# Output projection: its last ten token tiles placed between the first positions of the feed forward

## The edit

Only the first six projection tiles stand alone. The other ten are placed between positions 0 to 24 of the feed forward, one after positions 1, 3, 6, 8 and so on to 23. For these ten, ScalarE copies the product from PSUM to a staging tile (ST0, ST1), and GpSimd adds it to the residual in SBUF. The first three input tiles of the feed forward are read from where the residual sums leave them in SBUF, not loaded back from DRAM, and their transposes follow tiles 3, 4 and 5; the fourth and fifth are loaded during the projection, after the stores of tiles 5 and 8. The four loads of W2T are issued after the stores of tiles 9, 11, 13 and 15. The barrier is split: each engine reports that it has passed, SyncE waits for all of them and for the stores, clears the semaphores and reports; TensorE waits for that report at position 49, ScalarE at 34, VectorE at 35. The memory layout moves so that no tile of the first positions lies over one that the projection still reads: HS is filled in the order HSG, OPR is stored by groups of tokens, and f_y takes the PSUM of s0 and s1. GpSimd's weight casts at the end of the first feed forward get waits of their own for the memory that they overwrite.

The diff, cut to its core (the second block's calls differ from the first's only in the stage's letter, its semaphores and the barrier numbers):

```diff
+HSG = (0, 4, 1, 5, 2, 6, 3, 7, 8, 9, 10, 11)
...
+
+
+def opr_at(c, gr):
+
...
+
+
+def mixed():
+
+    for j in range(6):
+        yield "tile", j
+    for p in range(MIXPOS):
+        yield "pos", p
+        if p in MIXTILES:
+            yield "tile", MIXTILES[p]
 
 
...
-    v.wait_ge(S["ldx%d" % b], 16 * (j // 2 + 1))
+    if j >= 3:
+        v.wait_ge(S["ldx%d" % b], 16 * ((j - 1) // 2))
+        x, x0 = XIN, b * D
+    else:
+        v.drain()
+        x, x0 = g["AXIN"], j * D
...
             s.wait_ge(S["stx%d" % (j - 2)], 16)
+            if j < 5:
+                s.wait_ge(SF["xn"], j - 1)
             oload(j + 6)
...
+        if j in W2_AT:
+            q = W2_AT.index(j)
+            s.dma_start(g["W2T"][:, q * 8192:(q + 1) * 8192],
+                        bass.AP(dr["w2q"].tensor, q * 8192,
+                                [[HC * D, 128], [1, 8192]])).then_inc(SF["ldw2_%d" % q], 16)
     for k in range(8):
         s.wait_ge(S["stx%d" % k], 16 * (TT // 8))
...
+            continue
         t.wait_ge(S["epi"], 4 * (DC - 1) + j // 4 + 1)
-        if j >= 2:
+        if 2 <= j < 8:
             t.wait_ge(S["oadd"], j - 1)
+        elif j >= 8:
+            t.wait_ge(S["ocopy"], j - 7)
         for half in range(2):
             for c in range(DC):
                 i = t.matmul(SC[j % 2][:, half * 512:(half + 1) * 512],
-                             OPR[:, c * NTOK + j * 128:c * NTOK + (j + 1) * 128],
+                             OPR[:, opr_at(c, j // 4) + j % 4 * 128:opr_at(c, j // 4) + (j % 4 + 1) * 128],
                              WV[:, c * D + half * 512:c * D + (half + 1) * 512],
                              start=(c == 0), stop=(c == DC - 1))
         i.then_inc(S["oproj"], 1)
         if j in PRE_XTR:
-            ffn_xtr(t, g, SF, PRE_XTR.index(j))
-
-
-def attn_act(s, g, S, SF, which):
+            k = PRE_XTR.index(j)
+            t.wait_ge(S["epi"], 4 * DC)
+            ffn_xtr(t, g, SF, k, turn_bank(at, ("t", k)))
+
+
+def attn_act(s, g, S, SF, SB_, which):
     P = Plan(which)
     VB, PR, LC = g["VB"], g["PR"], g["LC"]
...
-        ffn_xev(s, g, SF, j)
-
-
-def attn_pool(p_, g, S, SF, which):
+        ffn_xev(s, g, SF, j, turn_bank(at, ("t", j)))
+        if j == 0:
+            ffn_xln(s, g, SF, 2)
+    def ocopy(j):
+
+        s.wait_ge(S["oproj"], j + 1)
+        if j >= 8:
+            s.wait_ge(S["oadd"], j - 1)
+        s.activation(g["ST%d" % (j % 2)][:], SC[j % 2][:], AF.Copy).then_inc(S["ocopy"], 1)
+
+    tile = None
+    for what, p in mixed():
+        if what == "tile":
+            tile = p
+        else:
+            if p >= SLAG and (p - SLAG) % 8 == 0:
+
+                s.wait_ge(S["oproj"], 4 * ((p - SLAG) // 8 + 1))
+            ffn_act(s, g, SF, SB_, 0, p, p + 1)
+            if tile is not None and tile >= 6:
+                ocopy(tile)
+                tile = None
+
+
+def attn_pool(p_, g, S, SF, SB_, which):
...
-def attn_dve(v, g, S, SF, which):
+    p_.wait_ge(S["oadd"], 6)
+    for what, j in mixed():
+        if what == "pos":
+            ffn_pool(p_, g, SF, SB_, 0, j, j + 1)
+        elif j >= 6:
+            p_.wait_ge(S["ocopy"], j - 5)
+            p_.wait_ge(S["ldo%d" % (j % 8)], 16 * (j // 8 + 1))
+            x = (g["AXIN"] if j % 8 < 4 else g["XO"])[:, (j % 4) * D:(j % 4 + 1) * D]
+            p_.tensor_tensor(x, g["ST%d" % (j % 2)][:], x, OP.add).then_inc(S["oadd"], 1)
+
+
...
             bmax(*w)
-    for j in range(TT):
+    for what, j in mixed():
+        if what == "pos":
+            ffn_dve(v, g, SF, SB_, 0, j, j + 1)
+            continue
+        if j >= 6:
+            continue
         v.wait_ge(S["oproj"], j + 1)
         v.wait_ge(S["ldo%d" % (j % 8)], 16 * (j // 8 + 1))
         x = (XIN if j % 8 < 4 else g["XO"])[:, (j % 4) * D:(j % 4 + 1) * D]
         v.tensor_tensor(x, SC[j % 2][:], x, OP.add).then_inc(S["oadd"], 1)
 
-        if j in PRE_STAT:
-            ffn_xstat(v, g, SF, PRE_STAT.index(j))
-        if j in PRE_QUANT:
-            if j == PRE_QUANT[0]:
+        if j < 3:
+            ffn_xstat(v, g, SF, j)
+        if 1 <= j < 4:
+            if j == 1:
                 v.wait_ge(S["pv"], P.steps)
-            ffn_xscale(v, g, SF, PRE_QUANT.index(j))
-            ffn_xround(v, g, SF, PRE_QUANT.index(j))
+            ffn_xscale(v, g, SF, j - 1)
+            ffn_xround(v, g, SF, j - 1)
 
...
-    for q in range(4):
-        s.dma_start(g["W2T"][:, q * 8192:(q + 1) * 8192],
-                    bass.AP(dr["w2q"].tensor, q * 8192,
-                            [[HC * D, 128], [1, 8192]])).then_inc(S["ldw2_%d" % q], 16)
-    ffn_xin(s, g, S, src, 3)
     for p in range(POS + 2):
         j = prelude_at(p + 8)
-        if j is not None and p % 16 == 8:
+        if j is not None and j > 4 and p % 16 == 8:
             ffn_xin(s, g, S, src, j)
         if p % HC == 20 and p // HC < NTC:
...
             first(p)
         m = p - HC - LAG
+        if m == 2:
+
+            t.wait_ge(SB_["bar_sync"], k_bar)
 
         if m >= 0 and m % HC == 2:
...
-def ffn_act(s, g, S):
+def ffn_act(s, g, S, SB_, k_bar, lo, hi):
     XIN, XN, XQT, HS = g["XIN"], g["XN"], g["XQT"], g["HS"]
     CW, CB = g["CONVP"], g["CONVB"]
     at, _ = bank_turns()
 
-    for p in range(POS + 1):
+    for p in range(lo, hi):
+        if p == HC + SLAG:
+
+            s.wait_ge(SB_["bar_sync"], k_bar)
...
-            h0 = (4 * G % RING) * TCH
...
+        p_.wait_ge(SB_["bar_sync"], k_bar)
         for d in range(DC):
+            if d == DC - 1:
+                p_.wait_ge(S["y"], NTC)
+            elif d >= 4:
...
+                done = NS // 4 - 7 + d
+                p_.wait_ge(S["hqfree"], done - done // 8)
             p_.wait_ge(SA["ldw%d" % (d % 2)], 16 * (d // 2 + 1))
             p_.tensor_copy(g["WV"][:, d * D:(d + 1) * D],
                            g["WST"][:, (d % 2) * D:(d % 2 + 1) * D]).then_inc(SA["wcast"], 1)
 
 
-def ffn_dve(v, g, S):
+def ffn_dve(v, g, S, SB_, k_bar, lo, hi):
     XIN, XN, HS, HQ, F, RS = (g[n] for n in ("XIN", "XN", "HS", "HQ", "FSC", "RS"))
...
+            if G == 7:
+
+                v.wait_ge(SB_["bar_sync"], k_bar)
...
+                sb(st, "PAD0", 128)
                 sb(st, "HS", RING * TCH)
-                sb(st, "PAD0", 128)
                 sb(st, "XIN", 2 * D); sb(st, "XN", 2 * D); sb(st, "XQ", 2 * D, BF16)
+                with ExitStack() as ost:
+                    sb(ost, "ST0", D)
                 sb(st, "DG", TCH); sb(st, "SB", 2 * TCH); sb(st, "PAD1", 256)
...
-                sb(st, "AM", 4 * TCH); sb(st, "AMH", 2 * TCH); sb(st, "PAD4", 512); sb(st, "T0", 3 * TCH)
-                sb(st, "U", URING * TCH); sb(st, "AMF", TCH); sb(st, "PAD2", 128)
+                sb(st, "PAD2", 2048); sb(st, "HQ", QRING * TCH, BF16); sb(st, "PAD4", 128)
                 sb(st, "XQT", 3 * DC * XW, BF16); sb(st, "PAD3", 872)
-                sb(st, "XRES", 4 * D); sb(st, "HQ", QRING * TCH, BF16)
+                sb(st, "XRES", 4 * D)
+                sb(st, "T0", 3 * TCH); sb(st, "U", URING * TCH)
+                sb(st, "AM", 4 * TCH); sb(st, "AMH", 2 * TCH)
+                with ExitStack() as ost:
+                    sb(ost, "ST1", D)
+                sb(st, "AMF", TCH)
+                for k in range(4):
+                    ps(st, "f_y%d" % k, 512)
...
+                for e in ENGS[1:]:
+                    s.wait_ge(SB_["bar_" + e], 2)
                 for h in SA.values():
                     s.sem_clear(h)
+                s.sem_inc(SB_["bar_sync"], 1)
...
-                attn_dve(v, g, SA, SF1, "a")
-                barrier(v, "vector", SB_, 2)
-                ffn_dve(v, g, SF1)
+                attn_dve(v, g, SA, SF1, SB_, "a")
+                passed(v, "vector", SB_)
+                ffn_dve(v, g, SF1, SB_, 2, MIXPOS, POS + 2)
```

More of the change, by code:

```diff
@@ L38, in rows_ap @@
     return bass.AP(t, 0, [[t.ap().ap[0][0], rows]] + dims)
+def opr_at(c, gr):
+    return c // 4 * 8192 + gr * 2048 + c % 4 * 512
 def barrier(eng, me, S, k):
@@ L46, in barrier, with passed @@
         eng.wait_ge(S["bar_" + o], k)
+def passed(eng, me, S):
+    eng.drain()
+    eng.sem_inc(S["bar_" + me], 1)
 def ffn_xin(s, g, S, src, j):
-    if j >= 2:
+    if j >= 5:
         s.wait_ge(S["xn"], j - 1)
@@ L56, in ffn_xin, with ffn_xtr @@
                 bass.AP(g["dr"][src].tensor, j * 128 * D, [[D, 128], [1, D]])).then_inc(S["ldx%d" % (j % 2)], 16)
-def ffn_xtr(t, g, S, j, bank=3):
+def ffn_xtr(t, g, S, j, bank):
     t.wait_ge(S["xq"], j + 1)
-    if 0 < j < 3:
-        t.wait_ge(S["xcol"], j)
     for c in range(DC):
@@ L74, in ffn_xln, with ffn_xev @@
         s.wait_ge(S["xq"], j - 1)
-    s.activation(XN[:, (j % 2) * D:(j % 2 + 1) * D], XIN[:, (j % 2) * D:(j % 2 + 1) * D],
+    x = XIN[:, (j % 2) * D:(j % 2 + 1) * D] if j >= 3 else g["AXIN"][:, j * D:(j + 1) * D]
+    s.activation(XN[:, (j % 2) * D:(j % 2 + 1) * D], x,
                  AF.Identity, scale=g["RS"][:, j % 2:j % 2 + 1],
```

(146 more changed lines are left out.)

## The computation

```
x: (8, 2048, 1024)                        # one row of the 8 per core
x = x + attn_a(layernorm(x)) @ W_out      # causal, 16 heads of 64
x = x + ffn(layernorm(x))
x = x + attn_b(layernorm(x)) @ Wo         # two softmaxes subtracted, 8 heads of 128
x = x + ffn(layernorm(x))
ffn(x) = bit_linear(silu(conv3(bit_linear(x, w1)) + conv_b), w2)
    # 1024 -> 4096 -> 1024; conv3: depthwise over tokens, per channel
    # bit_linear rounds each token to 8 bits by its own maximum, and the weights to -1, 0, 1
```

## Where the time went without the edit

| what | value |
|---|---|
| time, median of 3 | 2564.28 us |
| the profiled execution's own time, its span (slowest of 8 cores) | 2564.49 us, 2562.9 us |
| spans of the 8 cores | 2545.7 to 2562.9 us |
| busy: PE, DVE, ACT, POOL | 86%, 61%, 68%, 22% |
| first block: first projection matmul, last residual sum, first f_h matmul | 560.28, 624.28, 629.28 us |
| second block: last residual sum starts | 1983.18 us |
| one residual sum (VectorE, 128x1024 from PSUM) | 1.23 us |
| statistics of one input tile on VectorE, from first to last start | 587.55 to 589.27 us |
| its quantisation on VectorE (maximum to XQ) | 595.45 to 598.78 us |
| ScalarE evicting 128x1024 bf16 from PSUM (XQT, f_t) | 1.04 us |
| GpSimd product of 128x1024 f32 (L1416), mean | 2.009 us |
| SyncE: first f_h matmul to first W2T load issued, first block | 629.28 to 633.67 us |

### Its profile

The page is one execution under the profiler, slowest core; times in us unless marked ns, Lnnn a source line. Parts: engine busy times, 40 slices in busy tenths (PEclk is TensorE's granted clock), DMA queues, the critical chain, the costliest instruction groups (busy, mean ns, idle before and its releaser), DMA issues.

```text
span 2562.9 us, 54562 instructions; the slowest of 8 cores (2545.7 to 2562.9 us)
## 1 busy us (share of the span) xinstructions
PE 2195.4 (86%) x17540; PEld 1254.8 (49%) x17540; DVE 1575.9 (61%) x3403; ACT 1752.5 (68%) x2343; POOL 552.9 (22%) x552
## 2 busy tenths in 40 slices
PE   3978888877589999997889999999978589999998
PEld 1434433433355555553445555555543455555563
DVE  2467788724788788772524454545445688888772
ACT  2557778851467777774458999899971477777775
POOL 2232222200022222323222222221100022222322
PEclk9989989979899999999899999999999899999999
DMA  7566677736301111003511000000306301111000
GB/s 208 174 200 197 202 216 217 210 120 222 107 18 51 50 51 42 34 34 111 160 59 34 18 18 18 18 2 2 100 34 220 134 18 50 50 51 42 34 34 33
DMA packets 103863, 230.24 MB, mean 90 GB/s; under 512 B 8226, under 2 KB 57508, under 8 KB 102564
## 3 DMA queue, kind: packets, MB, share of 16 engines
q1 hardware_dynamic: 103588, 226.75, 27.4%
HBM read 184.78 MB, written 41.94 MB: 88 GB/s over the span
## 4 chain that ended last, share of the span: by engine, by line
PE 55%; DVEq 11%; DVE 9%; ACT 9%; issue 8%; DMA 5%; POOL 1%; SPq 1%; ACTq 1%; POOLq 0%
PE f_y L1308 12%; PE f_h L1292 10%; PE s L668 7%; ACT PR L822 5%; PE o0b L690 5%; PE m0b L628 4%; DVEq L1457 4%; PE s L616 4%; PE o1b L690 3%; PE s L757 3%; PE m0a L628 2%; PE o2b L690 2%; DVE T L1455 2%; ACT HS L1372 1%; DVEq L135 1%
## 5 line engine op out<-in xcount | busy, mean ns | idle before, releaser
L822 ACT ACTIVATE PR<-s,LC 128x1024 bf16<-128x1024 f32 (+1 forms) x832 | 839.4, 1067 | 159.1 <-PE s L668 118.9
L1292 PE MATMUL f_h<-XQT,W1T 128*128 128x258 bf16 x4096 | 550.6, 280 | 96.2 <-DVE U L1458 83.0
L1308 PE MATMUL f_y<-W2T,HQ 128*128 128x512 fp8e4 x2048 | 525.4, 386 | 44.8 <-DVE XRES L1444 32.7
L1292 PEld LDWEIGHTS f_h<-XQT,W1T 128*128 128x128 fp8e4 x4096 | 402.3, 100 | 259.0 <-issue 127.0
L1355 ACT ACTIVATE T<-f_h,CONVB,CONVP 128x256 f32<-128x256 f32 x512 | 284.3, 555 | 236.1 <-PE f_h L1292 231.9
L668 PE MATMUL s<-QT,KT 64*128 64x512 bf16 (+3 forms) x1664 | 324.7, 385 | 49.0 <-ACT PR L822 45.6
L1455 DVE SCALAR_TENSOR_TENSOR T<-f_h,CONVP,T 128x256 f32<-128x256 f32 x512 | 245.1, 479 | 156.6 <-ACT T L1355 131.9
L1416 POOL TENSOR_TENSOR HS<-HS,SB 128x1024 f32<-128x1024 f32 x128 | 253.4, 2009 | 340.2 <-ACT SB L1394 340.2
L1308 PEld LDWEIGHTS f_y<-W2T,HQ 128*128 128x128 bf16 x2048 | 195.9, 98 | 235.4 <-issue 88.0
L1364 ACT ACTIVATE HS<-U 128x256 f32<-128x256 f32 x512 | 219.0, 428 | 86.5 <-DVE U L1458 84.8
L1458 DVE SCALAR_TENSOR_TENSOR U<-f_h,CONVP,T 128x256 f32<-128x256 f32 x512 | 247.7, 484 | 40.4 <-issue 2.6
(11 more groups left out here) (160 smaller groups left out, 2605.3 us busy)
## 6 DMA issues: line engine op xcount, KB each, us to landing
WU<-w SPq DMA_DIRECT2D x64, 512.0 KB, 5.4
AXIN<-w SPq DMA_DIRECT2D x44, 512.0 KB, 5.1
AXIN<-x SPq DMA_DIRECT2D x24, 512.0 KB, 6.3
WST<-wqkv SPq DMA_DIRECT2D x24, 512.0 KB, 7.7
AXIN<-xb SPq DMA_DIRECT2D x24, 512.0 KB, 5.5
W1T<-w1q SPq DMA_DIRECT2D x8, 1024.0 KB, 13.9
XIN<-xa SPq DMA_DIRECT2D x16, 512.0 KB, 5.9
W2T<-w2q SPq DMA_DIRECT2D x8, 1024.0 KB, 10.8
```

Source lines behind the costliest of these rows:

```text
L822: s.activation(free_ap(PR, (n % PRING) * 1024 + r * 128, w), free_ap(SC[n % 2], r * 128, w), AF.Exp, scale=0.125, bias=LC[:, 28 + c % 2:29 ...
L1292: mm = t.matmul(g["f_h%d" % turn_bank(at, ("h", n))][:, 0:XW], W1T[:, d * DH + ch * 128:d * DH + (ch + 1) * 128], XQT[:, x0 + d * XW:x0 + ...
L1308: mm = t.matmul(g["f_y%d" % (2 * k + half)][:], HQ[:, (m % QRING) * TCH + k * 128:(m % QRING) * TCH + (k + 1) * 128], W2T[:, ch * D + half ...
```

## Timing with the edit

Run time went down by 2.6%.

The changed kernel takes 2497.33 us (median of 4 runs, 2495.43 to 2501.64) beside 2564.23 us for the kernel before, a ratio of 0.9742 with a 95% interval of 0.9723 to 0.9761. The profiled execution's span on its slowest core, core 7, is 2495.3 us; the eight cores span 2476.5 to 2495.3 us.

The account below looks back on a forecast made before the run. The prediction took the seam as bound by TensorE, then barrier and load waits, then VectorE; 37 us less, about 7 given back, leaves some 30 us per block, twice: 60 us, hence 2504 us, range 2484 to 2526.

Parts of the forecast that it names:

- The mixed stretch: After the first six tiles: ten tiles and 25 positions take 57 us on TensorE, with VectorE and ScalarE hidden.
- The first six tiles: Projection tiles with preparation of three input tiles: VectorE bounds them, 23 us, or 29 with first tile and handovers.
- The gain up to the 25th position: From the projection's first matmul to position 25's end: 123 us before, 86 after, 37 less per block.
- The give-back: At position 33 VectorE meets the sixth input tile, issued only after the last store: about 7 us given back.
- The way to under 2%: Fourth and sixth tile loads share the queue; VectorE waits 10 us at each; blocks gain only 20 us, near 2524.
- Copies and GpSimd sums: Beside the ten late tiles, the copies and GpSimd sums have 5.7 us per tile.
- The barrier: At the seam, between projection and feed forward: TensorE idles 5.18 us.

Follow-up runs that it names:

- the serial order: Changed kernel with all ten late tiles ahead of position 0, nothing else altered: ratio 0.9842 to the kernel before, 26 us above the changed kernel.

## Review

### Why the prediction was right, and which term was mis-sized

The prediction was 2504 us, range 2484 to 2526, and faster by over 2%; measured were 2497.3 us and 2.6%. It said that the seam between attention and feed forward loses time to a barrier, to an input tile queued behind 4 MB of weights, and to positions bound by VectorE at 1.6 us while TensorE needs 0.89, and that all three would be hidden under TensorE's ten projection tiles. The mechanism was right. Two of its sizes were not, and their errors offset each other.

**The cause.** TensorE stood still at the seam at the barrier and behind the fourth input tile; now it does not, and the positions bound by VectorE run beside tiles bound by TensorE. The two seams together, from first projection matmul to first matmul of the second product (f_y), fell from 334.8 to 271.5 us, 63.3 of the 66.9 us that the kernel gained. With the ten tiles put ahead of the first position again and all else left as changed, the seams took 296.2 us. So 38.6 us come from waits that are gone, and 24.7 us from the overlap. The first figure agrees with the idle times of TensorE before: 5.18 us at the barrier and 17.61 us behind the fourth input tile in the first block, 5.23 and 11.16 us in the second, 39.2 us together.

**The mixed stretch: right.** Ten tiles of 3.5 us and 25 positions of 0.89 us were to take 57 us with VectorE (40 us of work) and ScalarE (37) hidden. The trace has 57.5 us, of which TensorE is busy 57.49, VectorE 36.9 and ScalarE 32.2.

**The first six tiles: 29 us foretold, 31.4 measured.** VectorE does bound them: TensorE waits 2.30 us for a quantised tile and 0.53 us for a residual sum ahead of tile 5. Left out were the eviction of the third transposed tile (1.04 us on ScalarE) and its handovers, and that a pause of TensorE can cost clock. The granted clock is 1.00 from 582 to 584 us, where TensorE is busy 0.61 of 2 us, and 0.57 from 584 to 588; tile 5 then takes 5.30 us where its neighbour took 3.61. The Trainium skill, "TensorE: Matmul & The Clock Gate", Part 1, says that the throttled state is the default and that activity releases it. By that rule a pause can be paid again in the work after it, and the trace agrees here: the slow tile follows the pause, at the lower of the two levels (1.2 GHz) for most of it. Not every pause is followed by this: in the kernel before, on its slowest core, TensorE idled 2.79 us ahead of a transpose, and the four tiles behind it took 13.98 us at a granted clock of 1.00 (on another core of that run, after 2.88 us, they took 15.66). In the mixed stretch, which has no pauses, the clock stays at 1.00, the upper level.

**The gain up to the 25th position: 37 us per block foretold, 34.8 and 30.4 measured.** The forecast read the first block of the slowest core and took it twice. There it was right within 3 us: the 25th position ended 125.4 us after the first projection matmul before (123 foretold) and 88.9 after (86 foretold). In the second block it ended at 119.2 before and 88.6 after. The wait behind the fourth input tile was 11.16 us there and not 17.61, so there was less to gain; SyncE clears no semaphores there, and clearing them had held back the weights, and the tile queued behind them, by over 4 us in the first block. By the medians of all cores the two blocks gained 34.8 and 30.4 us up to this place, 65.2 instead of 74.

**The give-back: the term that was mis-sized most.** 7 us per block were charged for the sixth input tile, loaded only after the last store and the clearing of semaphores. With that tile loaded during the projection the seam shrank 3.2 us in the first block and 0.1 us in the second. VectorE waits 3.9 us for it in the first block and not at all in the second, where SyncE clears no semaphores at this point. I had applied a cost of the first block to both and doubled its size: 3.3 us instead of 14.

**Why the sum still came out: in part luck.** Up to the 25th position 8.8 us fewer were gained than foretold; behind it about 2 us were given back and not 14. The two nearly cancel, and the seams gained 63.3 us where 60 were foretold. In the second block alone, 37 - 7 and 30.4 - 0 give the same 30 us for different reasons. The other 3.6 us of the result lie outside the seams; what they are stays open.

**The way to under 2%: did not come.** It had VectorE wait 10 us each for the fourth and the sixth tile. The waits are 4.34 and 3.91 us in the first block, and the first costs TensorE nothing, since tiles stand between the positions.

**Copies and GpSimd sums: hidden, and not needed for the gain.** A copy takes 1.0 us and a sum 2.36 us, against 5.7 us per tile. With the ten sums back on VectorE the seams are 1.1 us longer in all and the time cannot be told apart (ratio 0.975 against 0.9742). The Trainium skill, "GPSIMD Engine Reference", section 3 (Performance versus the Vector engine), puts a two-input add there at about twice VectorE's time; the trace agrees, 2.36 us beside VectorE's 1.23 us for the same tile read from PSUM. The same page, section 1, lists no access to PSUM for GpSimd, which no run here tries; by it the ScalarE copy cannot be dropped while GpSimd sums. The sums also have a price on VectorE that was left out: once in each block one falls on the last operation of a quantisation, which then takes 2.68 us and not 0.75. VectorE has slack in the mixed stretch, so it costs TensorE nothing there.

**The barrier, priced by its place.** Closed again after the mixed stretch it costs 13.4 us in the two seams; closed between the last tile and the first position of the serial order it costs 30.8 us. The prediction named only the 5 us that it cost before. At the serial place TensorE stands still 16.9 us in the first block, because the chain to it has grown by a copy, a slower sum (2.4 us), a store that takes 7.6 us to land among W2T loads, and about 5 us of clearing semaphores, which before came behind the barrier; in the second block, without the clearing, it stands still 9.6 us. So the split barrier is no refinement here: without it the serial order keeps only 7.8 us of the 63.3.

**A cheaper part.** In the kernel before, loading the fourth input tile ahead of the 4 MB of W2T alone shortened the seams by 20.6 us and the time by 21 us (ratio 0.9918).

Not separated: what reading the first three input tiles in SBUF is worth by itself. No run undoes it alone.

### What to carry to other kernels

Where one stage ends bound by one engine and the next begins bound by another, lay the two side by side, and price it as the sum over the engine that is full in the mix; here that sum was right to half a microsecond. Before that, look at the order of the queue at the seam: the small load that the next stage needs first goes ahead of the large one, which alone gave a third of the gain. A wait or a gain found in one of two similar stages must be looked up in the other before it is doubled: here both had been taken from the first block, and only because their errors had opposite signs did the sum hold.

### What the runs showed of the hardware

Clearing 82 semaphores one by one holds SyncE for about 5 us: in the chain after, the last store has landed at 656.4 us and the next load is issued at 661.5 us. A store of 512 KB took 2.6 us to land with little else in flight and 7.6 us with two other stores and a 1 MB load issued in the 7 us before it. When TensorE had idled 2.30 us, run 0.61 us of transposes and idled 0.53 us more, the granted clock was 0.57 over the next 4 us; an idle time of 2.79 us in the kernel before was followed by a clock of 1.00, while behind one of 2.88 us on another core four tiles took 15.66 us in place of 13.98.

GpSimd's sums slowed some of VectorE's work and not the rest. The convolution's operations took 0.48 us in the mixed stretch as elsewhere. But the last operation of a tile's quantisation (128x1024 f32 to bf16, both in SBUF) took 2.68 us when a GpSimd sum was running as it started, once per block on every core, where it takes 0.75 us otherwise, and that sum took 2.66 us where the others take 2.36. With the sums on VectorE instead, that operation never took longer than 0.76 us.
